# Second half's tokenizer tail moved ahead of the first half's layer, and dummy products redistributed

**Profiler page.** The page is one execution under the profiler, slowest core; times in us unless marked ns, Lnnn a source line. Parts: engine busy times, 40 slices in busy tenths (PEclk is TensorE's granted clock), DMA queues, the critical chain, the costliest instruction groups (busy, mean ns, idle before and its releaser), DMA issues.

```text
span 239.5 us, 3990 instructions
## 1 busy us (share of the span) xinstructions
PE 222.5 (93%) x1444; PEld 178.6 (75%) x1444; DVE 137.1 (57%) x424; ACT 71.2 (30%) x178; POOL 59.4 (25%) x118
## 2 busy tenths in 40 slices
PE   8999999999879987999998989999988799999995
PEld 6888888889868876879777867978766574655673
DVE  2597577576667566374755465857857746240312
ACT  2133322375575453203310521040203032220200
POOL 0043571574520140020231410302129150000000
PEclk9999999999999999599999995999999999999999
DMA  6999446910000000069999950000001213885001
GB/s 190 342 350 370 157 121 221 432 77 4 0 0 4 0 3 0 0 234 421 407 245 405 426 234 0 3 0 0 4 0 34 67 36 84 324 311 160 0 0 66
DMA packets 9747, 34.31 MB, mean 143 GB/s; under 512 B 1280, under 2 KB 3840, under 8 KB 7424
## 3 DMA queue, kind: packets, MB, share of 16 engines
q1 hardware_dynamic: 9728, 34.07, 39.5%
HBM read 32.88 MB, written 0.39 MB: 139 GB/s over the span
## 4 chain that ended last, share of the span: by engine, by line
PE 79%; DVE 8%; POOL 3%; issue 3%; ACT 3%; DMA 2%; SPq 1%; DVEq 0%; POOLq 0%
PE bank L442 17%; PE bank L992 6%; PE bank L966 6%; PE bank L673 5%; PE bank L664 5%; PE bank L566 4%; PE bank L431 4%; PE bank L591 4%; PE bank L544 3%; PE bank L723 3%; PE bank L454 2%; PE bank L734 2%; PE bank L999 2%; POOL bench L2028 2%; PE bank L467 2%
## 5 line engine op out<-in xcount | busy, mean ns | idle before, releaser
L442 PE MATMUL bank<-desk,bench 118*126 118x256 f32 x190 | 43.9, 385 | 0.0
L442 PEld LDWEIGHTS bank<-desk,bench 118*126 118x126 f32 x190 | 35.6, 192 | 5.1 <-DMA desk<-conv_w 0.3
L431 PE MATMUL bank<-zeros 128*128 128x256 f32 x126 | 33.1, 402 | 1.1 <-POOL small L1924 1.1
L1929 POOL TENSOR_TENSOR small<-small 96x2 f32<-96x2 f32 (+2 forms) x15 | 10.0, 665 | 75.2 <-DVE small L1261 53.3
L431 PEld LDWEIGHTS bank<-zeros 128*128 128x128 f32 x126 | 23.8, 199 | 4.8 <-POOL small L1924 1.1
L1689 ACT ACTIVATE attic<-bank,cols 128x126 f32<-128x126 f32 x38 | 15.2, 453 | 12.9 <-PE bank L454 12.9
L1045 DVE TENSOR_REDUCE bench<-bench 118x70 f32<-118x630 f32 x19 | 14.7, 798 | 7.0 <-DMA bench<-patches 7.0
L1745 ACT ACTIVATE bench<-bank 128x384 f32<-128x384 f32 x8 | 3.9, 491 | 39.5 <-PE bank L657 39.5
L1682 ACT ACTIVATE desk<-bank 126x256 f32<-126x256 f32 x19 | 7.3, 384 | 26.3 <-PE bank L442 22.1
L1937 POOL TENSOR_TENSOR small<-small 126x1 f32<-126x1 f32 x19 | 10.6, 567 | 15.8 <-DVE small L1051 11.7
L664 PE MATMUL bank<-bench,layw 128*128 128x192 f32 x72 | 12.9, 332 | 1.5 <-ACT bench L1745 1.4
(11 more groups left out here) (197 smaller groups left out, 404.8 us busy)
## 6 DMA issues: line engine op xcount, KB each, us to landing
attic<-experts SPq DMA_DIRECT2D x10, 1024.0 KB, 8.8
desk<-experts SPq DMA_DIRECT2D x6, 1024.0 KB, 13.4
bench<-patches SPq DMA_DIRECT2D x19, 315.0 KB, 4.7
desk<-tokenizer_w SPq DMA_DIRECT2D x4, 576.0 KB, 6.3
layw<-layer_w SPq DMA_DIRECT2D x1, 2184.0 KB, 11.7
attic<-bias SPq DMA_DIRECT2D x8, 256.0 KB, 12.3
cons<-constants SPq DMA_DIRECT2D x1, 1258.0 KB, 7.1
desk<-conv_w SPq DMA_DIRECT2D x5, 128.0 KB, 3.4
```

Of the source, the lines that this page charges most:

```text
L431: mm(bank[b][:, 0:C], zeros[:, 0:P], zeros[:, :], start=True, stop=True)
L442: i = mm(conv_bank[t % 2][0:TP, 0:C], xt[t % XRING][0:KP, k, :], convw[0:KP, k, :], start=(k == 0), stop=(k == KX - 1))
L1929: pool.tensor_tensor(rs, var, half[0:parts, 0:rs.shape[1]], ALU.pow).then_inc(s(name), 1)
```

**Timings so far.**

| | before |
|---|---|
| time, median of 2 runs | 245.69 us |
| profiled execution, its own time | 241.28 us |
| its span | 239.5 us |
| PE busy | 222.5 us (93%) |
| PE products of zeros (L431) | 126 passes, 33.1 us |
| DVE busy | 137.1 us (57%) |
| ACT busy | 71.2 us (30%) |
| chain that ended last, share on PE | 79% |

**Reference program.**

```python
def _L0_tok_ref(pixel_values, ...):
    pe = conv(pixel_values, conv_w)                       # 14 x 14 patches, 256 channels
    q = _ln(red) @ la_wq                                  # red: the mean of a window's 9 patches
    k_, v_ = split(_ln(win) @ la_wkv)
    agg = softmax(q * scale @ k_) @ v_
    local_out = red + agg @ la_proj_w + la_proj_b
    gk, gv = split(_ln(local_out) @ ga_wkv)
    gagg = softmax(gq * scale @ gk) @ gv                  # gq from the class embedding
    cls_out = cls + gagg @ ga_proj_w + ga_proj_b
    return concatenate([local_out @ mod_w + mod_b, cls_out])

h = concatenate([cls_tok, _L0_tok_ref(x, ...)])           # 6 tokens an image
h = h + _L0_attn_ref(_layernorm(h), ...)                  # gated linear scan over the 6 tokens
h = h + _L0_ffn_ref(_layernorm(h), weight)                # ternary weight
h = h + _L1_attn_ref(_layernorm(h), ...)                  # 16 heads with latents, causal
h = h + _L1_ffn_ref(_layernorm(h), ...)                   # 8 experts, each takes its top 48 tokens
```

**Patch.** Four things are edited. In PE's list from `values(1)` on, the steps of half 1's tail come ahead of the steps of group 0's layer: `local_major(1)` comes ahead of `ternary_mean`, `states(0)` comes behind `global_values(1)`, and `mix(0)` behind `global_spread(1)`. `val_and_gate` is split in two calls, with `local_back(1)` between them. `turn_x(0, 1)` comes ahead of `ternary(0)`. VectorE's and ScalarE's lists follow the same order. In that stretch 18 products of zeros become 10. Elsewhere seven are added: one behind `scores(9)`, two behind `turn_att(8)`, one ahead of `att_scores(0)`, one ahead of `ternary(1)`, one during the top-k, one ahead of the gather. That makes the total one less than before.

```diff
-            def val_and_gate(g):
+            def val_in(g):
                 pe.wait_ge(s(f"xT_ready{g}"), 1)
                 pe.wait_ge(s("layw_in"), 16)
                 for m in range(KC):
                     channels(4 * g + 3, m * GT, lw["w_in"], C + m * P, xT[:, g], "val_mm")
+
+            def gate_in(g):
                 for m in range(KC):
                     channels(4 * g + 2, m * GT, lw["w_in"], m * P, xT[:, g], "gate_mm")
...
             scores(9)
+            keep_warm(0, 1)
             turn_att(6)
...
             turn_att(8)
+            keep_warm(0, 2)
             global_spread(0)
...
             keep_warm(4, 1)
             local_proj(1)
-            keep_warm(4, 2)
             turn_x(0, 0)
+            local_major(1)
             ternary_mean()
-            val_and_gate(0)
-            local_major(1)
-            keep_warm(4, 3)
-            states(0)
+            val_in(0)
             local_back(1)
-            keep_warm(4, 2)
+            gate_in(0)
             global_scores(1)
             global_values(1)
+            states(0)
+            keep_warm(4, 2)
+            global_spread(1)
+            keep_warm(4, 1)
             mix(0)
-            global_spread(1)
-            keep_warm(4, 4)
             global_proj(1)
-            keep_warm(4, 2)
-            turn_x(1, 0)
+            keep_warm(4, 1)
             tokens_major(1)
             pe.wait_ge(s("val_ready"), KC)
+            keep_warm(3, 5)
+            turn_x(1, 0)
+            keep_warm(3, 1)
+            turn_x(0, 1)
             ternary(0)
-            keep_warm(3, 5)
-            turn_x(0, 1)
-            val_and_gate(1)
+            val_in(1)
+            gate_in(1)
             states(1)
...
             head_products(0)
             keep_warm(7, 2)
+            keep_warm(7, 1)
             att_scores(0)
             turn_x(1, 1)
+            keep_warm(7, 1)
             ternary(1)
...
-            keep_warm(3, 14)
+            keep_warm(3, 15)
             pe.wait_ge(s("top"), 2 * TOP_ROUNDS)
...
+            keep_warm(0, 1)
             gather(0)
```

VectorE's list:

```diff
             local_out(1)
+            local_stats(1)
             ternary_scale()
+            local_norm(1)
+            val_out(0)
             ternary_weight()
-            local_stats(1)
-            val_out(0)
-            local_norm(1)
             gates_out(0)
-            scan(0)
             global_shift(1)
             global_norm(1)
+            scan(0)
+            global_mix(1)
+            class_out(1)
             add_gated(0)
-            global_mix(1)
+            norm_stats(0, 1)
             norm(1, 0)
-            class_out(1)
-            norm_stats(0, 1)
+            norm(0, 1)
             add_ternary(0)
-            norm(0, 1)
+            val_out(1)
             norm(2, 0)
-            val_out(1)
             gates_out(1)
```

ScalarE's list:

```diff
             xT_out(0, 0)
+            mod_out(1)
+            keys_in(1)
             gates(0)
-            mod_out(1)
-            states_out(0)
-            keys_in(1)
-            with_norm(0, 0)
             global_exp(1)
             values_out(1)
+            states_out(0)
+            with_norm(0, 0)
+            tokens_out(1)
             xT_out(1, 0)
-            tokens_out(1)
             xT_out(0, 1)
```

**Outcome.** New time over old: 0.9757, so faster.

| | before | after |
|---|---|---|
| time, median | 240.67 us (10 runs, 239.29 to 246.11) | 233.96 us (11 runs, 232.36 to 236.05) |
| ratio after to before | | 0.9757, 95% interval 0.9707 to 0.9806 |
| profiled execution, its own time | 241.28 us | 233.44 us |
| its span | 239.5 us | 231.7 us |
| mean granted clock in it | 0.971 | 0.992 |

The 245.69 us that the prediction starts from was the median of two runs; they are the two slowest of the ten above. One and the same kernel differs from execution to execution in how long TensorE's clock is at its lower level, and the ratio leaves out those that took over 1.5% more than the fastest of the same kernel.

A forecast was written before the change was run, and what follows sets the result against it. PE sets the end through most of the span, but from 104 to 128 us waits for chains across the engines. Clock 3.6 + order 3 - 0.2 = 6.4 us, so 245.7 becomes 239.3 us, range 235 to 244.5.

The forecast's parts named there:

- The starting point: The time of the kernel before that the prediction subtracted its saving from: 245.7 us.
- The 6.4: Whole predicted saving in us: 3.6 for the clock, 3 for the order, less 0.2.
- The two lower-clock stretches go: TensorE at 95.5 to 100 and 145 to 150 us: added products of zeros restore full clock, 1.8 us saved each.
- The reason I gave for it: Each half-clock stretch follows PE idle time: 1.28 us ahead of the global spread, 0.80 us ahead of the attention scores.
- The order: Reordered lists from 104 to 128 us bring half 1's tail ahead of group 0's steps; 3 us saved for the whole.
- the products taken out: Ten products of zeros where 18 stood in the reordered stretch; they lay in waits and give nothing of their own.
- half 1's local transposes come 3 us earlier: Transposes of half 1's local output, at 108.92 us behind group 0's value and gate products, start some 3 us earlier.
- tokens_major(1) and turn_x(0, 1) 4 to 6 us: tokens_major(1), at 122.55 us, comes 4 to 6 us earlier, and turn_x(0, 1), at 127.68, about as much.
- The way to the other side: Reordered stretch: gaps bring a new half-clock stretch of 2.5 to 5 us, saved latency returns as waiting; 245 to 247 us.
- the two products in the top-k and ahead of the gather: Products of zeros added in the top-k and ahead of the gather: they cost nothing or 0.4 us.

**Why the forecast of the ratio was right and that of the time wrong.**

The change made the kernel faster by 2.4% (ratio 0.9757, interval 0.9707 to 0.9806). The main cause is in two parts of about equal size: the latency of the two interleaved chains between 101 and 128 us, 4.25 us in the traces (29.53 to 25.28 us), and less time at TensorE's lower clock, 2.27 and 1.23 us in the traces. Of the 4.25 us, 2.2 come from issuing eight products of zeros less, and 2.05 from the new order. At the one mean clock that both kernels reached, 0.978, one execution of the changed kernel took 235.81 us and six of the kernel before took 239.3 to 241.1, which fits the 4 us of the chains.

**The starting point: this is the step that failed.** The forecast was 245.7 less 6.4, so 239.3 us, with a range of 235 to 244.5; the kernel took 233.96. The 6.4 was near what was measured: 6.7 us between the medians, 5.8 by the ratio (0.0243 x 240.67), and 7.8 between the profiled spans. But 245.69 was the median of two runs that took 245.27 and 246.11, and the median of ten is 240.67. The rows themselves came from an execution that took 241.28 us, and 241.28 less 6.4 is 234.9. This could be seen ahead of the forecast: the profiled execution took 4.4 us less than the median beside it. Forecast as a ratio, 0.974 met 0.976. In part that is luck: two of the terms behind the 6.4 were off by 1 and by 2.2 us, in opposite directions, as shown below.

**The two lower-clock stretches go: half right.** The forecast was that the stretches from 95.5 to 100 and from 145 to 150 us, at half clock, go by the products added beside them, and give 1.8 us each. Measured in the traces were 2.27 for the first, which disappeared, and 1.23 for the second, which shrank from 6.8 us (143 to 149.8) to 3.4 (139 to 142.4) and now falls on ternary(1) (3.54 us). That the 2.27 is the clock's price, and not the three products' own, shows in the kernel that has only VectorE's and ScalarE's lists in the new order. Up to local_proj(1) all its lists are those of before; its profiled execution ran there at full clock, and local_proj(1) came at 101.00 us, as in the changed kernel (101.01). With the seven products added outside the stretch alone, the kernel took 238.16 us, ratio 0.9864 (0.9820 to 0.9909), and saved nothing between local_proj(1) and turn_x(2, 0) (29.52 us). Its nine executions have a mean granted clock of 0.989, against 0.966 for 18 of the kernel before on the same chip, and the changed kernel without the seven fell back to 0.968 (four executions), from 0.990 with them. This shows that the seven products together raise the clock. It doesn't show that each acts in its place: the second low stretch lasted 3.4 us in two traces without any product added around the attention scores as well, and the third piece took 45.30 and 45.45 us there, where the changed kernel takes 45.59.

**The reason I gave for it: not borne out as put.** I had read the 1.28 us of idle time ahead of the global spread as what brings the low clock. With three products added in the last attention tiles alone, that idle time was 0.40 us and the clock was at 0.50 all the same, from about 96.8 to 103.6 us. And with VectorE's and ScalarE's lists alone in the new order, the 1.28 us stood there and PE ran through that place at full clock: attend(9), 2.57 us at half clock, took 1.52. So one wait does not decide it from execution to execution. The Trainium skill, "TensorE: Matmul & The Clock Gate", Part 1, says of the first products of a kernel that the number of those that run at the lower clock varies from run to run of one kernel. Here the low stretches lie further on, and they vary as well: the changed kernel's executions had mean clocks between 0.978 and 1.000 and took 236.05 to 232.36 us. What makes the clock fall in one execution and not in another stays open.

**The order: mechanism right, its size mixed with another's.** I counted 3 us for the new order and nothing for the products taken out, since "they lay in waits". Both terms were mis-sized, and the second had a wrong reason. With the eight taken out of the old order, the stretch from local_proj(1) to turn_x(2, 0) went from 29.53 to 27.34 us. That is the term I put at nothing. One place can be read from the trace of before, here with the norm on VectorE that turn_x(0, 0) waits for, local_proj(1), two products of zeros, and turn_x(0, 0):

```profile
103.22 0.73 DVE L1270 TENSOR_SCALAR bench<-bench,small 96x256 f32<-96x256 f32 x2
```

```profile
103.28 1.16 PE L591 MATMUL bank<-desk 128*128 128x128 f32 x8
104.27 1.03 PE L431 MATMUL bank<-zeros 128*128 128x256 f32 x4
105.14 0.49 PE L657 MATMUL bank<-cons,bench 96*128 96x96 f32 x4
```

The norm had ended at 103.95 us, so from 104.27 on only the two products stood in the way, for 0.87 us; without them turn_x(0, 0) did come 0.87 us sooner behind local_proj(1). The order then gives 27.34 to 25.28, so 2.06 us and not 3. Two further kernels confirm the split: all of the change but the order took 27.36 us there, and all of the change but the seven products elsewhere took 25.27. So these two parts and the clock's add up. The split is for this way round, products first; the new order with all 18 products was not run.

**Forecast: half 1's local transposes come 3 us earlier, tokens_major(1) and turn_x(0, 1) 4 to 6 us.** The transposes came 6.05 us earlier, the other two 6.45 and 7.48 us earlier, of which 2.27 is the clock's share ahead of the stretch; what the stretch itself gave is 3.8, 4.2 and 5.2. Of the last about 1 us went again at once, as ternary(0) now stands between turn_x(0, 1) and the second half's products: from turn_x(0, 1) to turn_x(2, 0) it takes 6.09 us in place of 5.13.

**The way to the other side did not come.** The fear was that eight products fewer bring a new low clock in the stretch. The granted clock from 104 to 128 us is 1.00 in the changed kernel's profile, and its mean over the executions rose. It stays open for the kernel with the eight taken out alone: two of its four executions had a mean clock of 0.944, lower than any of 25 executions of the kernel before. Where their low stretches lie, no trace shows.

**What would have been lost with less than the whole.** With VectorE's and ScalarE's lists in the new order but PE's in the old, the kernel took 251.74 us, ratio 1.0409: PE stood idle for 2.91 us ahead of mix(0) and 3.84 us ahead of turn_x(1, 0). The new order brought its 2 us with all three lists changed; which two of them would do, no other run shows.

**Not settled:** what the two products in the top-k and ahead of the gather do. From turn_x(3, 1) to the end the traces of before and after take 59.87 and 59.82 us, so at full clock they give next to nothing. Without them, two of five traces had a low clock behind turn_x(3, 1), as the changed kernel without the seven at 186 to 190 us, where the piece took 61.3 us (235.6 - 174.31). With them none of three had. That is too few to say that they hold the clock.

**What to carry to other kernels.**

Take the starting time from the execution whose rows you read, or forecast a ratio, when two timed runs lie 2% above the profiled one. Filler work that stands directly ahead of a step on a latency chain is not free, even on an engine with "waits to spare": compare the end of the step's last operand with the start of the filler and of the step; filler that runs when the operand is ready delays the step by its own time (here 0.87 us at one place; 2.2 us in all, with what the delays brought behind them). Where two chains are interleaved over several engines, reorder every engine's list alike, and measure a piece between two marks at full clock rather than the whole time when the clock scatters the total by 1 to 2%.

**What the runs showed of the hardware that was not expected.**

In the eight traces the lower clock lasted 3.4 or 6.8 us at a time, once 10.2, and the mean granted clocks of the executions of the changed kernel and of the kernel before lie near 1.000, 0.993, 0.985, 0.978, 0.972, 0.965, 0.958 and 0.951. Each step down cost about 1.0 to 1.5 us: of the kernel before, executions took 239.3 to 241.1 us at 0.978, 241.1 to 242.1 at 0.972 and 242.5 to 242.7 at 0.965. So most of what two executions of one kernel differ by is read off their clocks.

Time at half clock cost less than half of itself where PE is tied to other engines. In the two traces the changed kernel has about 10 us less at the low clock (13.7 to 3.4), and the two pieces that hold it got 3.5 us shorter. In the first of them 6.8 us at the low clock cost 2.27. Where PE was busy throughout, it cost nearly its half: in the kernel with the seven products alone 3.4 us at the low clock, from 69.2 us on, delayed the work from there to 74.4 us by 1.63.

The low clock did not need a long wait. In the trace with three products added PE was busy throughout from 95.5 to 103 us, the longest idle time of the 5 us ahead of the fall was 0.40 us, and the clock was at 0.50 from 96.8 us on.
